# First attention of a two-layer transformer: sixteen heads packed two to 32 partitions, output projection over two row blocks

**Profiler page.** One profiled execution on the slowest core, in us unless ns is written; L12 is line 12 of the kernel. 1 busy time (PEld: TensorE's weight loads), 2 busy tenths in 40 slices (PEclk: granted clock), 3 DMA queues, 4 the chain that ended last, 5 costly groups with the idle time before them and its releaser, 6 DMA issues. The chain is left out here.

```text
span 1056.3 us, 21929 instructions
## 1 busy us (share of the span) xinstructions
PE 905.5 (86%) x7928; PEld 762.2 (72%) x7928; DVE 645.2 (61%) x1627; ACT 508.7 (48%) x1146; POOL 366.3 (35%) x371
## 2 busy tenths in 40 slices
PE   2997699999999629999918999999999999984777
PEld 2565577778787627888717999999989899982344
DVE  5425488887978312242125577777777777655876
ACT  2312366666656301105244646565556556437763
POOL 2100344564655438400025535444353533210000
PEclk8768799997978559999956999999999999996989
DMA  8400200000000047745000000000000000000003
GB/s 189 128 16 0 81 2 2 8 10 10 13 13 8 15 115 259 246 153 187 15 22 12 13 6 8 6 5 9 0 9 0 7 0 0 2 1 0 1 7 80
DMA packets 32136, 43.76 MB, mean 41 GB/s; under 512 B 9240, under 2 KB 26210, under 8 KB 32068
## 3 DMA queue, kind: packets, MB, share of 16 engines
q1 hardware_dynamic: 21776, 32.29, 10.5%
q0 software_dynamic: 8880, 10.50, 3.5%
q10 hardware_dynamic: 1412, 0.05, 0.1%
HBM read 34.14 MB, written 9.04 MB: 41 GB/s over the span
## 5 line engine op out<-in xcount | busy, mean ns | idle before, releaser
L1600 ACT ACTIVATE ta_o_hi<-ps 128x276 fp32r<-128x276 f32 x256 | 98.9, 403 | 146.4 <-PE ps L1526 146.4
L1543 PE MATMUL ps<-ta_o_hi,tied_w_hi 128*128 128x276 f32 x512 | 159.6, 312 | 0.0
L1747 DVE TENSOR_TENSOR ta_o_lo<-ps,ta_o_hi 128x276 fp32r<-128x276 f32 x256 | 105.3, 445 | 87.0 <-ACT ta_o_hi L1600 86.2
L1544 PE MATMUL ps<-ta_o_lo,tied_w_hi 128*128 128x276 f32 x512 | 148.6, 290 | 0.0
L1545 PE MATMUL ps<-ta_o_hi,tied_w_lo 128*128 128x276 f32 x512 | 148.4, 290 | 0.0
L1859 POOL TENSOR_TENSOR ta_e<-ta_e,ta_rc 69x552 f32<-69x552 f32 x64 | 70.9, 1107 | 163.3 <-DVE ta_rc L1733 163.2
L1543 PEld LDWEIGHTS ps<-ta_o_hi,tied_w_hi 128*128 128x128 f32 x512 | 97.1, 190 | 5.5 <-issue 3.9
L1069 POOL TENSOR_TENSOR at_e<-at_e,at_rc 69x552 f32<-69x552 f32 x64 | 69.6, 1107 | 80.8 <-DVE at_rc L1005 80.7
L1544 PEld LDWEIGHTS ps<-ta_o_lo,tied_w_hi 128*128 128x128 f32 x512 | 97.2, 190 | 0.0
L1545 PEld LDWEIGHTS ps<-ta_o_hi,tied_w_lo 128*128 128x128 f32 x512 | 97.0, 189 | 0.0
L1524 PE MATMUL ps<-ta_at_hi,ta_xhi 69*128 69x276 f32 x256 | 78.5, 307 | 5.6 <-DVE H L1753 3.8
(11 more groups left out here) (287 smaller groups left out, 2123.9 us busy)
## 6 DMA issues: line engine op xcount, KB each, us to landing
w<-in_L_ffn_W SPq DMA_DIRECT2D x16, 1024.0 KB, 7.8
ex_tied_w<-in_L_attn_weight POOLq DMA_DIRECT2D x4, 1024.0 KB, 10.6
img_hi<-in_x SPq DMA_DIRECT2D x4, 576.0 KB, 10.6
expert_rows<-zero SPq DMA_DIRECT2D x4, 552.0 KB
wide<-expert_rows SPq DMA_DIRECT2D x8, 276.0 KB
expert_outputs<-ex_y SPq DMA_DIRECT2D x8, 276.0 KB
img_lo<-in_x SPq DMA_DIRECT2D x2, 576.0 KB, 17.4
out<-H SPq DMA_DIRECT2D x8, 144.0 KB
```

The source lines that it names most:

```text
L1543: pe.matmul(o, w_hi, o_hi, start=(g == 0 and t == 0), stop=False)
L1544: pe.matmul(o, w_hi, o_lo, start=False, stop=False)
L1600: return act.activation(dst, src, ACT.Copy)
L1747: dve.tensor_tensor(ol[g % 2][:, :, c, o:o + NT], vb[:, j, 0:CW].rearrange("p (h t) -> p h t", h=4), oh[g % 2][:, :, c, o:o + NT], ALU.sub ...
```

**Old kernel.**

| what | value |
|---|---|
| time, median of 3 runs | 1061.48 us (1054.57 to 1062.7) |
| the profiled execution, time | 1058.1 us |
| its span | 1056.3 us |
| granted TensorE clock, mean over the span | 0.899 |
| TensorE matmul busy | 905.5 us (86%) |
| VectorE busy | 645.2 us (61%) |
| ScalarE busy | 508.7 us (48%) |
| GpSimd busy | 366.3 us (35%) |
| `project` (L712), 256 instructions: busy | 40.8 us |
| `weigh` (L702), 1024 instructions, the part from 130 us on: busy | 23.6 us |
| a copy of `out_heads` (L815, 128x276), median | 400 ns |
| the first attention in the span | about 130 to 373 us |

**Reference program.**

```python
def _L0_attn_ref(x, w_qkv, w_proj, b_proj):      # x = layernorm(h): 32 x 69 x 256
    DIM, HEADS = 256, 16
    HEAD_DIM = DIM // HEADS                      # 16
    SCALE = HEAD_DIM ** (-0.5)
    B, N, C = x.shape
    qkv = jnp.einsum('bnc,cd->bnd', x, w_qkv)
    qkv = qkv.reshape(B, N, 3, HEADS, HEAD_DIM).transpose(2, 0, 3, 1, 4)
    q, k, v = (qkv[0], qkv[1], qkv[2])
    attn = jnp.einsum('bhqd,bhkd->bhqk', q, k) * SCALE
    attn = jax.nn.softmax(attn, axis=-1)
    out = jnp.einsum('bhqk,bhkd->bhqd', attn, v)
    out = out.transpose(0, 2, 1, 3).reshape(B, N, C)
    return jnp.einsum('bnc,cd->bnd', out, w_proj) + b_proj
...
h = h + _L0_attn_ref(_layernorm(h, axis=-1), L0_attn_w_qkv, L0_attn_w_proj, L0_attn_b_proj)
```

**Modification.** V is laid out as 48 columns for two heads: the first head's 16 columns, 16 zeros, the second head's 16 columns. A slice of 32 columns from column 0 is (V of the first head, zeros), and one from column 16 is (zeros, V of the second). `weigh` accumulates the two products of a couple of heads in the same 32 partitions of PSUM. The number and shapes of its matmuls stay. The result has 2 blocks of 128 full rows in place of 4 half empty ones, so `out_heads` copies 128x138 in place of 128x276, and `project` has 4 matmuls a pair in place of 8. The projection weights are loaded unpadded, in one transfer of 256 KB in place of 16 of 16 KB, and aren't zeroed first.

```diff
--- before.py
+++ after.py
@@ -35,7 +35,6 @@
 NE = 8
 CAP = NB * NT // NE
 FF = 1024
-CH = NH // 4
 HALF = 8 * NT
 CW = 4 * NT
 RG = 4
@@ -449,9 +448,9 @@
     sb = lambda n, s, d=F32: ctx.enter_context(nc.sbuf_tensor(n, s, d))
     k.wqk = sb("at_wqk", [128, 2, 2, D])
     k.wv = sb("at_wv", [128, 2, D])
-    k.wo = sb("at_wo", [128, CH, D])
+    k.wo = sb("at_wo", [128, 2, D])
     k.bo = sb("at_bo", [128, 2])
-    k.vp = [sb(f"at_vp{i}", [NT, 2, NH, HP]) for i in range(2)]
+    k.vp = [sb(f"at_vp{i}", [NT, 2, 2, 4, 3 * HD]) for i in range(2)]
     k.wr = sb("rt_w", [128, 2, NE])
     k.tri = sb("rt_before", [NT, NT])
     k.ones = sb("rt_ones", [NT, NT])
@@ -462,12 +461,11 @@
     k.s_at_w = k.sem("s_at_w")
     k.s_at_z = k.sem("s_at_pads_zeroed")
     k.s_rt_c = k.sem("s_rt_constants")
-    k.AT_LOADS = 2 * 3 + NH + 2
+    k.AT_LOADS = 2 * 3 + 1 + 2
 
 
 def attention_zeros(pool, k):
 
-    pool.memset(k.wo[:], 0.0).then_inc(k.s_at_z, 1)
     for q in range(2):
         pool.memset(k.vp[q][:], 0.0).then_inc(k.s_at_z, 1)
 
@@ -501,12 +499,7 @@
     sp.dma_start(k.bo[:], ins["L0_attn_b_proj"].rearrange("(e p) -> p e", e=2),
                  allow_slow_non_contiguous=True).then_inc(k.s_at_w, 16)
     sp.dma_start(k.wr[:], ins["L0_ffn_Wr"].rearrange("(c p) e -> p c e", p=128)).then_inc(k.s_at_w, 16)
-    sp.wait_ge(k.s_at_z, 1)
-    for r in range(4):
-        for c in range(CH):
-            h = 4 * c + r
-            sp.dma_start(k.wo[HP * r:HP * r + HD, c, :],
-                         ins["L0_attn_w_proj"][HD * h:HD * h + HD, :]).then_inc(k.s_at_w, 16)
+    sp.dma_start(k.wo[:], ins["L0_attn_w_proj"].rearrange("(m p) d -> p m d", p=128)).then_inc(k.s_at_w, 16)
 
 
 def attention(nc, k, ins):
@@ -546,7 +539,7 @@
         sm = four("at_sum", [NT, 8])
         rc = four("at_rc", [NT, 8])
         ets = two("at_et", [NT, HALF])
-        oT = two("at_oT", [128, CH, W2T])
+        oT = two("at_oT", [128, 2, W2T])
         pT = two("at_pT", [128, 2, W2T])
         s_par = sem("s_at_parity")
         s_st, s_mv, s_ve, s_rs, s_nm, s_hn = (
@@ -562,7 +555,7 @@
         s_sc = [sem(f"s_rt_scattered{q}") for q in range(2)]
         sc = k.ps[:, 0:4, 0:2 * W2T]
         tb = k.ps[0:NT, 4:6, 0:CW]
-        vb = k.ps[:, 4:6, CW:CW + W2T]
+        vb = k.ps[:, 4:6, CW:CW + NT]
         mb = [k.bank[6], k.bank[7]]
         LAST = PAIRS - 1
         GROUPS = NB // RG
@@ -697,20 +690,20 @@
             def weigh(i, q, j):
                 pe.wait_ge(s_te, unit(i, q, 2 * j + 2))
                 for m in range(2):
-                    for c in range(2):
+                    for e in range(2):
                         for r in range(4):
-                            x = pe.matmul(vb[HP * r:HP * r + HP, m, NT * c:NT * c + NT],
-                                          k.vp[q][:, j, 8 * m + 4 * c + r, :],
-                                          ets[m][:, CW * c + NT * r:CW * c + NT * r + NT], start=True, stop=True)
+                            h = 2 * r + e
+                            x = pe.matmul(vb[HP * r:HP * r + HP, m, :], k.vp[q][:, j, m, r, HD * e:HD * e + HP],
+                                          ets[m][:, NT * h:NT * h + NT], start=(e == 0), stop=(e == 1))
                 x.then_inc(s_PV, 1)
 
             def project(i, q, u):
                 pe.wait_ge(s_xa, sample(i, q, 2))
                 b = fill(u)
                 for e in range(2):
-                    for c in range(CH):
-                        x = pe.matmul(b[:, W2T * e:W2T * e + W2T], k.wo[:, c, 128 * e:128 * e + 128], oT[q][:, c, :],
-                                      start=(c == 0), stop=(c == CH - 1))
+                    for m in range(2):
+                        x = pe.matmul(b[:, W2T * e:W2T * e + W2T], k.wo[:, m, 128 * e:128 * e + 128], oT[q][:, m, :],
+                                      start=(m == 0), stop=(m == 1))
                 x.then_inc(s_full[u[0]], 1)
 
             def back(q, up, u):
@@ -786,7 +779,7 @@
                     logits(q, use(i, q, RT), use(i, q, LG))
 
             pe.wait_ge(k.s_at_w, 16 * k.AT_LOADS)
-            pe.wait_ge(k.s_at_z, 3)
+            pe.wait_ge(k.s_at_z, 2)
             pe.wait_ge(k.s_rt_c, 6)
             for q in range(2):
                 turn_tokens(0, q, FIRST[HT, q])
@@ -850,8 +843,8 @@
 
             def v_pad(q, u):
                 b = filled(act, u)
-                copy(k.vp[q][:, :, :, 0:HD].rearrange("p j h e -> p (j h) e"),
-                     b[0:NT, :].rearrange("p (g e) -> p g e", e=HD)).then_inc(s_drained[u[0]], 1)
+                copy(k.vp[q][:].rearrange("p j m r (x d) -> p (j m r) x d", x=3)[:, :, 0:3:2, :],
+                     b[0:NT, :].rearrange("p (g x d) -> p g x d", x=2, d=HD)).then_inc(s_drained[u[0]], 1)
 
             def exps(i, q, j):
                 for m in range(2):
@@ -865,8 +858,7 @@
 
             def out_heads(i, q, j):
                 act.wait_ge(s_PV, sample(i, q, j) + 1)
-                copy(oT[q][:, :, NT * j:NT * j + NT].rearrange("p (m c) t -> p m c t", m=2),
-                     vb.rearrange("p m (c t) -> p m c t", c=2)).then_inc(s_xa, 1)
+                copy(oT[q][:, :, NT * j:NT * j + NT], vb).then_inc(s_xa, 1)
 
             def pair(i, q, prev, nxt, two_on):
                 ni, nq = after(i, q)
```

**After the run.** Slower: a run takes 1.6% more time than it did.

The kernel after takes 1077.67 us (median of 4 runs, 1075.24 to 1080.54), the kernel before in the same comparison 1062.09 us (4 runs, 1054.57 to 1062.8). The ratio is 1.0164, with a 95% interval of 1.0109 to 1.0219: slower, by 16 us between the medians (the ratio is that of the means). The profiled execution of the kernel after took 1080.54 us, with a mean granted clock of 0.865 (before: 0.899).

What follows compares the result with a forecast made beforehand. In the first attention TensorE and VectorE were taken as nearly full (28.16 and 26.14 of 30 us). Gains of about 1, 3 and 6 us sum to 10, of which 9 were taken: 1052 us, range 1040 to 1062.

Steps and rivals of the forecast that it cites:

- The work removed: First attention's projection: 2.13 us a pair to about 1.07, 4.03 to about 2.0 at low clock; about 20 us of TensorE's work.
- No gain in pairs with routing: First attention, full clock: VectorE hardly waits for the exponentials, so 0.3 us or nothing a pair; eight pairs, about 1 us.
- The first pairs gain 1 us: First attention, three pairs without routing: each may gain the whole 1 us.
- the term of 3 us: First attention: three first pairs without routing at 1 us each, 3 us off.
- The low clock was taken as given: First attention at clock about 0.6: TensorE sets the pace; about four pairs gain 1.5 us each, 6 us.
- The way to end slower: Matmul-bound stages behind: freed work shifts low-clock stretches into them, outweighing the gain; 1065 us. Slower by over 1%: chance 0.04.

**Why the prediction was wrong.**

**What made the kernel slower.** Half a projection less leaves TensorE waits of 0.81 to 1.20 us for GpSimd in about every second pair, 0.3 before. Behind each of the six between 150 and 350 us TensorE's granted clock fell and stayed low for 14 to 17 us, so that its mean there went from 0.91 to 0.75. With the projection issued twice, and all else of the change kept, the clock was 0.92 and the kernel took 1055.82 us, against 1057.86 before. With the projection halved in the old kernel by leaving out half of the heads, and nothing else changed, the clock was 0.79 and it took 1074.34 us. The work taken away is the cause; the packing is not. Where work is put back matters too: with the change whole and four idle matmuls a pair ahead of the wait, no wait for GpSimd was left between 150 and 350 us, the clock was 0.95 and the kernel took 1044.04 us. With the same matmuls behind it the waits stayed, the clock fell behind each of those over 1.1 us, and the kernel took 1079.47 us. No run tells the wait itself from the work missing right ahead of it.

**The work removed: right.** The forecast was that the projection of a pair goes from 2.13 to about 1.07 us at full clock and from 4.03 to about 2.0 at the low one. It went to 1.16 and 2.19, with the matmuls of the weighing unchanged (32 instructions a sample, 0.69 us in both kernels). The smaller copy behind the weighing, put at 0.2 us less a sample and left out of the sum, went from 0.40 to about 0.28 us.

**No gain in pairs with routing: right.** The forecast said that in such a pair VectorE comes to its sums only behind the routing, so that 0.3 us or nothing is gained. In the pair compared, the distance from its first turn to the first turn of its second sample stayed the same (6.97 against 6.99 us). With idle matmuls that kept the clock up, the whole pair took 13.88 us in place of 14.05.

**The first pairs gain 1 us: right in size, but only one pair had it.** The forecast gave the three pairs without routing 1 us each. At full clock one took 11.60 us (135.65 to 147.25) in place of 12.47 (136.89 to 149.36), 0.9 less. The next one already ran into a low clock, so the term of 3 us did not come about.

**The low clock was taken as given: this step failed.** The forecast put 6 of its 10 us there: it counted about four pairs at low clock and a gain of 1.5 us in each, as if halving TensorE's work could not change how often the clock is low. It was low for 50% of 150 to 350 us in place of 18%, and a routing pair in which it fell took 17.57 us in place of 14.05. From projection to projection, two pairs with a low stretch took 33.5 us (179.49 to 212.97) against 28.2 for two at full clock in the kernel before. Four more falls between 150 and 350 us than the two behind such a wait before make about 21 us, an estimate; measured are 18.2 us up to the experts. That the freed time had to turn into a wait could be told from the same argument that gave no gain: if GpSimd divides no earlier, TensorE waits longer for it, and the wait went from 0.28 to 1.20 us. What the clock makes of such a wait the rows before showed only faintly: two of five waits of 0.20 to 0.31 us had a fall behind them.

**The way to end slower was named in the wrong place.** The text saw the low stretches move into the matmul-bound stages behind. From the first matmul of the experts to the end it was 666.7 us in the kernel before and 666.5 in the old kernel with half a projection, which has nearly the same loss. In the traced run of the kernel after, the slowest of its four, it was 671.1, 4.4 more; whether the change brings these is open. For the most part it was the attention's own clock that fell, and a chance of 0.04 for slower was far too small.

**Short waits and the clock.** From 150 to 350 us no wait of TensorE in the kernel after is over 1.2 us; those for GpSimd add up to 6.7 us in 6 times, and the clock swings between its two levels. The Trainium skill, "TensorE: Matmul & The Clock Gate", section "A second HAM failure mode: psum-queue depth-cycling", tells of another kernel, of bf16 matmuls cycling through PSUM, in which frequent short idle times between groups of matmuls made the clock swing between the two. This trace agrees, for float32 matmuls and waits on other engines.

**What to carry to other kernels.**

Before taking work off a nearly full TensorE, ask which wait the freed time becomes. If another engine sets the pace there, the time is not gained, and the clock may fall and take back more: here 20 us of matmuls removed made 16 us lost. It then pays to compare with a version that fills the freed time with idle matmuls where TensorE would wait, and nowhere on the path of another engine: ahead of the wait they made 1044.04 us, behind it 1079.47, against about 1058 of the kernel before.

**What the runs showed of the hardware.**

That waits this short go with a low clock was not expected. The kernel after in steps of 10 us:

```profile
180.00:190.00 10.00, 8.64 (x100) 6.99 (x99) 8.81 (x26) 7.05 (x16) 3.46 (x4) 0.81 0.01 2
190.00:200.00 10.00, 10.00 (x94) 9.06 (x94) 7.16 (x23) 3.20 (x9) 4.28 (x4) 0.50 0.01 2
200.00:210.00 10.00, 9.44 (x138) 7.28 (x140) 6.07 (x11) 7.61 (x16) 2.17 (x2) 0.84 0.01 2
210.00:220.00 10.00, 8.52 (x124) 6.87 (x124) 9.45 (x30) 5.61 (x16) 8.76 (x8) 1.00 0.07 16
220.00:230.00 10.00, 9.57 (x91) 8.49 (x90) 7.15 (x13) 5.36 (x12) 2.81 (x4) 0.52 0.01 2
```

It swings. At full clock TensorE is faster than the engines around it and waits (8.64 and 8.52 us busy of 10); the clock goes to 0.50; now TensorE has no idle time (10.00 of 10 us), the others wait for it, the clock comes back, and it begins again. From 150 to 350 us all six falls came less than 2 us behind the end of a wait for GpSimd ahead of the second sample's first turn: 0.81 us at 153.84, 1.20 at 185.93, 1.18 at 219.38, and 1.17 at 253.14, 287.08 and 321.12.

The other traces agree. In the old kernel with half a projection there were six waits of 0.82 to 1.23 us, and in the kernel with idle matmuls behind the wait five of 1.14 to 1.15; each had a fall behind it within 3 us. After the shorter waits for GpSimd, of 0.20 to 0.38 us, in the kernel before and in the one with idle matmuls behind the wait, the clock fell in four of eleven cases. With the idle matmuls ahead of the next scores, and the same shortened projection, the waits from 150 to 320 us were 0.56 us at most and the clock did not fall; it fell at 328, behind waits of 0.81 and 0.72 us for ScalarE.
